# Turning the row maxima of an attention loop as float32 and splitting them from PSUM

### What does this kernel compute?

```python
q = (hidden @ Wq).reshape(b, s, 32, 16)
kv = hidden @ Wkv
k, v = kv[..., :16], kv[..., 16:]
scores = jnp.einsum('bqhd,bkd->bhqk', q, k) * 16 ** -0.5
bias = slopes[:, None, None] * (pos[None, None, :] - pos[None, :, None])
scores = jnp.where(causal, scores + bias, -jnp.inf)
attn = jax.nn.softmax(scores, axis=-1)
out = jnp.einsum('bhqk,bkd->bqhd', attn, v).reshape(b, s, h)
return out @ Wo
```

### What was edited?

The maxima are turned by TensorE as raw float32. VectorE then takes the high part, the middle part and the rest from PSUM, and GpSimd the low part. The constant is now in the mask that is loaded. The turn stands behind the second scores of an even step, where it stood behind the step's product with the values, and VectorE's work on it stands behind the second mask of that step.

```diff
--- before.py
+++ after.py
@@ -101,6 +101,7 @@
         "causal": hidden.astype(np.float32),
         "late": bf16_bits(np.stack([hidden[:, P:].T] * 2, 1)),
         "ident16": bf16_bits(np.eye(P)),
+        "causal_top": (hidden - 60 * np.log(2.0)).astype(np.float32),
         "slope_rows": slope_rows(), "key_rows": key_rows(),
         "pair_rows": np.concatenate([np.ones((2, P)), [[0], [-1]]], 1).astype(np.float32),
         "cos": cos, "sin": sin,
@@ -197,7 +198,6 @@
     PW = 2 * TB + 2 * P
     VW = 3 * HD0 + 1
     E0, E1 = 6, 7
-    TOP = float(4 * 15 * np.log(2.0))
 
 
     y = keep("y0", [P, BT, D], F32)
@@ -246,9 +246,8 @@
     ident16 = sb("ident16", [P, P], BF16)
     scrap = sb("scrap0", [P, 2, SW], BF16)
     neg_max = sb("neg_max0", [P, 2, 8], F32)
-    nm_parts = sb("nm_parts0", [P, 2, PARTS, 8], BF16)
-    nm_rest = sb("nm_rest0", [P, 8], F32)
-    nm_rows = sb("nm_rows0", [PARTS * 8, 2, P], BF16)
+    nm_rest = sb("nm_rest0", [8, 2, P], F32)
+    nm_rows = sb("nm_rows0", [8, 2, PARTS, P], BF16)
     prob = sb("prob0", [P, 3, PW], F32)
     prob_hi = sb("prob_hi0", [P, 4, PW], F16)
     prob_lo = sb("prob_lo0", [P, 4, PW], F16)
@@ -359,13 +358,13 @@
         hs = slice(4 * g % H0, 4 * g % H0 + 4)
         for n in range(PARTS):
             sp.dma_start(q_aug[KS + n:KS + n + 1, hs, :].rearrange("p h (a n) -> p (h a) n", a=BT),
-                         nm_rows[8 * n:8 * n + 8, g % 2, :]).then_inc(nm_in[g % 2], 16)
+                         nm_rows[:, g % 2, n, :]).then_inc(nm_in[g % 2], 16)
 
     def sync_consts(act):
         act.dma_start(q_aug[ROWS:KS, :, :], dram["slope_rows"].bitcast(BF16)).then_inc(small_in, 16)
         for n in range(2):
             act.dma_start(k_aug[n][ROWS:KX, :], dram["key_rows"].bitcast(BF16)).then_inc(small_in, 16)
-        act.dma_start(causal[:, :], dram["causal"]).then_inc(small_in, 16)
+        act.dma_start(causal[:, :], dram["causal_top"]).then_inc(small_in, 16)
         act.dma_start(late[:, :, :], dram["late"].bitcast(BF16)).then_inc(small_in, 16)
         act.dma_start(ident16[:, :], dram["ident16"].bitcast(BF16)).then_inc(small_in, 16)
         act.dma_start(gate_w[:, :, :], dram["gate_w"]).then_inc(small_in, 16)
@@ -403,6 +402,10 @@
         pl.wait_ge(q_mid, b * JT + j + 1)
         pl.tensor_tensor(q_stage[j % 2][:, 2, :], q_rest[j % 2][:, :], q_stage[j % 2][:, 1, :], ALU.subtract).then_inc(q_lo, 1)
 
+    def pool_max(pl, g):
+        pl.wait_ge(nm_split, 3 * g + 3)
+        pl.tensor_tensor(nm_rows[:, g % 2, 2, :], nm_rest[:, g % 2, :], nm_rows[:, g % 2, 1, :], ALU.subtract).then_inc(nm_out, 1)
+
     def pool_prob_lo(pl, p):
 
         pl.wait_ge(hi_out, p + 1)
@@ -435,6 +438,8 @@
 
     def pool_step(pl, i):
         b, s = divmod(i, PAIRS)
+        if i >= 3 and i % 2 == 1 and i // 2 <= GROUPS:
+            pool_max(pl, i // 2 - 1)
         if finishing(b - 2) and s == 1:
             ln3.inverse(pl, (b - 2) * BT + 1, minus_half)
         if within(b + 2) and s in (4, 8):
@@ -689,36 +694,24 @@
         dve.wait_ge(s_done, g + 1)
         group = i // 2
         if group >= 2 and i % 2 == 0 and x == 0:
-            dve.wait_ge(nm_split, 4 * (group - 1))
+            dve.wait_ge(nm_turned, group - 1)
         for qb, (c0, c1) in enumerate(((0, P), (P, SW))):
             n = (i % 2 * 2 + x) * 2 + qb
             dve.tensor_tensor_reduce(scrap[:, x, c0:c1], ps[x][:, c0:c1], causal[:, 2 * P - (c1 - c0):2 * P],
                                      -1.0, 3e38, ALU.add, ALU.min, neg_max[:, group % 2, n:n + 1]).then_inc(masked, 1)
 
-    def dve_max_high(dve, g):
-
-        raw, high = neg_max[:, g % 2, :], nm_parts[:, g % 2, 0, :]
-        dve.wait_ge(masked, 8 * g + 8)
-        if g >= 2:
-            dve.wait_ge(nm_turned, g - 1)
-        dve.tensor_scalar(high, raw, TOP, None, ALU.add).then_inc(nm_split, 1)
-        dve.wait_ge(nm_split, 4 * g + 1)
-        dve.scalar_tensor_tensor(nm_rest[:, :], raw, TOP, high, ALU.add, ALU.subtract).then_inc(nm_split, 1)
-
-    def dve_max_low(dve, g):
-
-        mid, low = (nm_parts[:, g % 2, n, :] for n in (1, 2))
-        dve.wait_ge(nm_split, 4 * g + 2)
-        dve.tensor_copy(mid, nm_rest[:, :]).then_inc(nm_split, 1)
-        dve.wait_ge(nm_split, 4 * g + 3)
-        dve.tensor_tensor(low, nm_rest[:, :], mid, ALU.subtract).then_inc(nm_split, 1)
-
-    def dve_max_out(dve, g):
-
+    def dve_max(dve, g):
+
+        raw, high, mid = ps[5][0:8, 0:P], nm_rows[:, g % 2, 0, :], nm_rows[:, g % 2, 1, :]
         dve.wait_ge(nm_turned, g + 1)
         if g >= 2:
             dve.wait_ge(nm_in[g % 2], 16 * PARTS * (g // 2))
-        dve.tensor_copy(nm_rows[:, g % 2, :], ps[5][0:PARTS * 8, 0:P]).then_inc(nm_out, 1)
+        dve.tensor_copy(high, raw).then_inc(nm_split, 1)
+        dve.wait_ge(nm_split, 3 * g + 1)
+        dve.tensor_tensor(mid, raw, high, ALU.subtract).then_inc(nm_split, 1)
+        if g >= 2:
+            dve.wait_ge(nm_out, g - 1)
+        dve.tensor_tensor(nm_rest[:, g % 2, :], raw, high, ALU.subtract).then_inc(nm_split, 1)
 
     def dve_o(dve, g):
 
@@ -813,17 +806,13 @@
         if b == 0 and s in (3, 7, 11, 13):
             dve_merge(dve, (3, 7, 11, 13).index(s))
         splits = i >= 2 and i % 2 == 0 and i // 2 <= GROUPS
-        if i >= 3 and i % 2 == 1 and i // 2 <= GROUPS:
-            dve_max_out(dve, i // 2 - 1)
-        if splits:
-            dve_max_high(dve, i // 2 - 1)
         if i < STEPS:
             dve_mask(dve, i, 0)
-        if splits:
-            dve_max_low(dve, i // 2 - 1)
         norm, n = dve_stats(dve, b, s)
         if i < STEPS:
             dve_mask(dve, i, 1)
+        if splits:
+            dve_max(dve, i // 2 - 1)
         if norm is not None:
             norm.moments(dve, n)
         if finishing(b - 2) and s == 1:
@@ -929,14 +918,13 @@
 
     def pe_max(pe, g, i):
 
-        pe.wait_ge(nm_split, 4 * g + 4)
+        pe.wait_ge(masked, 8 * g + 8)
         if g:
-            pe.wait_ge(nm_out, g)
+            pe.wait_ge(nm_split, 3 * g)
         if oT_before(i):
             pe.wait_ge(oT_out, 2 * oT_before(i))
         pe.wait_ge(v_out, v_before(i))
-        pe.matmul(ps[5][0:PARTS * 8, 0:P], nm_parts[:, g % 2, :, :].rearrange("p s n -> p (s n)"), ident16[:, :], start=True, stop=True)\
-          .then_inc(nm_turned, 1)
+        pe.transpose(ps[5][0:8, 0:P], neg_max[:, g % 2, :], ident[:, :]).then_inc(nm_turned, 1)
 
     def pe_late(pe, p, part):
 
@@ -977,7 +965,7 @@
     def pe_oT(pe, b, c, i):
 
         pe.wait_ge(o_norm, b * 8 + 2 * c + 2)
-        pe.wait_ge(nm_out, min((i - 1) // 2, GROUPS))
+        pe.wait_ge(nm_split, 3 * min((i - 1) // 2, GROUPS))
         pe.wait_ge(v_out, v_before(i))
         if oT_before(i):
             pe.wait_ge(oT_out, 2 * oT_before(i))
@@ -1025,12 +1013,12 @@
             pe_late(pe, p, 0)
         if i < STEPS:
             pe_scores(pe, i, 1)
+        if i >= 2 and i % 2 == 0 and i // 2 <= GROUPS:
+            pe_max(pe, i // 2 - 1, i)
         if 0 <= p < STEPS:
             pe_late(pe, p, 1)
         if 0 <= i - LV < STEPS:
             pe_pv(pe, i - LV)
-        if i >= 2 and i % 2 == 0 and i // 2 <= GROUPS:
-            pe_max(pe, i // 2 - 1, i)
         pe_beside(pe, i, b, s)
 
     def pe_beside(pe, i, b, s):
@@ -1040,7 +1028,7 @@
         if within(b) and s == 13:
             pe_oT(pe, b, 0, i)
         if within(b + 1) and s == 7:
-            pe.wait_ge(nm_out, (i - 1) // 2)
+            pe.wait_ge(nm_split, 3 * ((i - 1) // 2))
             if oT_before(i):
                 pe.wait_ge(oT_out, 2 * oT_before(i))
             pe_v(pe, b + 1)
```

### What does the profiler show before the change?

How to read it: one execution, slowest core, us unless ns; L and a number is a source line. 1 busy time by engine, 2 the same in 40 slices (tenths; PEclk the granted TensorE clock), 3 DMA queues, 4 the chain that set the end, 5 groups by cost and what they waited for, 6 DMA issues and landing times.

```text
span 1272.8 us, 22871 instructions
## 1 busy us (share of the span) xinstructions
PE 1108.4 (87%) x7400; PEld 956.2 (75%) x7400; DVE 795.1 (62%) x2357; ACT 602.9 (47%) x1441; POOL 603.9 (47%) x656
## 2 busy tenths in 40 slices
PE   3666777767677999999999999999999987999996
PEld 3345555545577899999898989998989965888884
DVE  3677777877667656565656566666565777244446
ACT  3244554544345566656565666666665542111110
POOL 1355665655345345444553545344535443444444
PEclk9688888887888999999999999999999988999998
DMA  7101010100210011000100111001000010111101
GB/s 247 49 30 46 26 57 16 62 25 2 96 51 34 2 50 34 27 24 33 49 33 0 49 33 49 0 33 49 33 0 1 2 50 25 50 50 48 35 17 66
DMA packets 36919, 50.37 MB, mean 40 GB/s; under 512 B 4835, under 2 KB 26225, under 8 KB 35827
## 3 DMA queue, kind: packets, MB, share of 16 engines
q1 hardware_dynamic: 36240, 49.27, 11.4%
q10 hardware_dynamic: 614, 0.29, 0.1%
HBM read 44.10 MB, written 5.24 MB: 39 GB/s over the span
## 4 chain that ended last, share of the span: by engine, by line
PE 58%; DVE 8%; ACT 4%; issue 3%; POOL 1%; DVEq 0%; ACTq 0%; POOLq 0%
PE bank L165 19%; PE bank L166 18%; PE bank L167 18%; PE bank L1441 2%; ACT prob L1610 1%; DVE q_sum L1711 1%; DVE q_sum L1706 1%; ACT q_rot L1577 1%; ACT q_rot L1576 1%; DVE pT_lo L1742 1%; DVE turn_tok L1229 1%; DVE post_six L1211 1%; DVE XT_lo L1299 1%; DVE acc L1229 0%; POOL prob L1887 0%
## 5 line engine op out<-in xcount | busy, mean ns | idle before, releaser
L165 PE MATMUL bank<-XT_hi,w_hi 128*128 128x256 f32 x768 | 221.9, 289 | 4.4 <-DVE XT_lo L1299 4.4
L166 PE MATMUL bank<-XT_lo,w_hi 128*128 128x256 f32 x768 | 218.6, 285 | 0.0
L167 PE MATMUL bank<-XT_hi,w_lo 128*128 128x256 f32 x768 | 218.4, 284 | 0.0
L165 PEld LDWEIGHTS bank<-XT_hi,w_hi 128*128 128x128 f32 x768 | 147.2, 192 | 4.6 <-DVE XT_lo L1299 4.6
L167 PEld LDWEIGHTS bank<-XT_hi,w_lo 128*128 128x128 f32 x768 | 147.0, 191 | 0.0
L166 PEld LDWEIGHTS bank<-XT_lo,w_hi 128*128 128x128 f32 x768 | 146.9, 191 | 0.0
L1610 ACT ACTIVATE prob<-prob,neg_max 128x128 f32<-128x128 f32 (+1 forms) x256 | 113.3, 445 | 67.3 <-DVE neg_max L1730 67.3
L411 POOL TENSOR_TENSOR prob_lo<-prob,prob_hi 128x768 f16<-128x768 f32 x64 | 105.9, 1656 | 78.3 <-ACT prob_hi L560 78.1
L1887 POOL TENSOR_SCALAR prob<-prob,row_inv 128x128 f32<-128x128 f32 (+1 forms) x256 | 137.6, 555 | 4.6 <-DVE row_inv L1738 4.6
L1879 POOL TENSOR_TENSOR q_rot<-q_rot,sin 128x512 f32<-128x512 f32 x64 | 82.3, 1287 | 86.3 <-ACT q_rot L1577 86.3
L165 PE MATMUL bank<-wo_hi,oT_hi 128*128 128x512 f32 x256 | 107.1, 418 | 5.0 <-DVE q_sum L1706 3.1
(11 more groups left out here) (193 smaller groups left out, 3294.2 us busy)
## 6 DMA issues: line engine op xcount, KB each, us to landing
wo_raw<-in_wo_dram SPq DMA_DIRECT2D x9, 1024.0 KB, 4.8
ffn_raw<-in_ffn_w_dram SPq DMA_DIRECT2D x11, 768.0 KB, 4.3
w_raw<-in_w_dram SPq DMA_DIRECT2D x8, 1024.0 KB, 6.2
q_aug<-q_bounce SPq DMA_DIRECT2D x112, 64.0 KB, 2.3
w_raw<-in_w_dram SPq DMA_DIRECT2D x8, 512.0 KB, 4.3
q_bounce<-q_stage SPq DMA_DIRECT2D x16, 192.0 KB, 2.0
X<-in_x_dram SPq DMA_DIRECT2D x4, 512.0 KB, 9.1
out_dram<-X SPq DMA_DIRECT2D x8, 256.0 KB, 2.0
```

Source lines behind the costliest of these rows:

```text
L165: pe.matmul(out, lh, rh, start=first, stop=False)
L166: pe.matmul(out, lh, rl, start=False, stop=False)
L167: return pe.matmul(out, ll, rh, start=False, stop=last)
```

### How long did it take before?

| what | value |
|---|---|
| time of 3 executions, median (lowest to highest) | 1278.4 us (1277.8 to 1280.25) |
| the profiled execution, its time and its span | 1274.93 us, 1272.8 us |
| TensorE busy | 1108.4 us (87%) |
| VectorE busy | 795.1 us (62%) |
| ScalarE busy | 602.9 us (47%) |
| GpSimd busy | 603.9 us (47%) |
| mean granted clock of TensorE | 0.937 of full speed |
| GpSimd, split of one step's probabilities (`pool_prob_lo`) | 1656 ns each, 64 times |

### What was expected?

No engine is full in layer 0's loop; TensorE's 71.4 us wait for VectorE's row maxima was taken to be on the path. Of 71 us, 25 return, leaving 46 us saved: 1,233 us, range 1,212 to 1,256.

### Faster or slower?

The edit saved 3.7% of the run time.

The changed kernel took 1231.7 us (median of 4 executions, 1229.99 to 1234.48), against 1279.33 us for the kernel before on the same chip. The ratio is 0.9631, with a 95% interval of 0.961 to 0.9652: 47.6 us less. The profiled execution took 1229.99 us with a span of 1228.2 us.

A forecast was written before the change was run, and what follows sets the result against it.

The forecast's parts named there:

- That wait is on the path: Layer 0's head-pair loop: TensorE's 71.4 us in 30 waits for VectorE's row maxima delay queued projections, next scores and VectorE's next masks.
- the new turn waits for nothing that the second scores of its step haven't waited for already: Turn of the raw maxima on TensorE: it needs only the masks of the step before, so the 71.4 us wait falls away.
- VectorE's terms: Per group VectorE loses five operations, 2,238 ns, and gains three PSUM reads, about 816 ns: 45 us less over 32 groups.
- The returning waits: TensorE in layer 0's loop: about a third of 71 us, 25 us, returns as waits for masks, output sums and arriving maxima.
- the granted clock, left out of the sum: Fewer long TensorE stops may lift the clock, 0.79 to 0.91 in the loop's stretches; counted only in the lower bound.
- The feared delay of the maxima: Low part queues behind GpSimd's 1.66 us split; every group's second scores wait over 2.5 us; then about 1,290 us.

### Why the time was forecast well and the reason was wrong

The forecast was 1,233 us and the kernel took 1231.7 us. The sum behind it was this: TensorE's wait of 71.4 us at the turn of the row maxima disappears, about a third of it returns as shorter waits, and 46 us remain. The total came out; the step that says what the 46 us come from failed, and two terms of the sum were off in opposite directions, so the near hit is in good part luck.

**The main cause is VectorE's work, which four small operations in SBUF made long.** In the layer's loop VectorE was the engine TensorE waited for, and the split of the row maxima cost it 60.4 us in four operations, of which their shortest instances would make 19.4 us. The rest was spent standing still while GpSimd worked: every instance of over 0.3 us ended 0.01 to 0.03 us behind the end of a GpSimd operation. The new split reads PSUM, is never held (at most 280 ns an operation), and takes 26.2 us in all. Put back into the changed kernel with nothing waiting for them, the four operations gave 1270.95 us: 39 of the 48 us were lost. Putting back TensorE's wait without them gave 1236.72 us, a loss of 5 us. With both it was 1282.27 us, and the kernel before took 1280.23 us beside it; the wait costs 11 us while VectorE is slow.

**The step "That wait is on the path" failed.** The prediction took the largest wait of TensorE for the cause. It was where TensorE happened to meet a late VectorE. Without it, but with the old work, TensorE waited 31.7 us for masks and 28.3 us for output copies instead. With the turn moved back behind the product with the values the kernel took 1232.34 us; the waits moved from the turn to the product. The plainest case is the kernel before with GpSimd's split of the probabilities cut from 768 columns to 8: it kept all four operations and the wait, 41.3 us of it, and took 1234.14 us. The four operations took 962 ns a group there instead of 1,886. That edit takes work from GpSimd too, but TensorE had waited only 4.4 us for GpSimd's low parts.

**That the new turn waits for nothing that the second scores of its step haven't waited for already failed as well.** It waits for the masks of the step before, as said, but also for the guard on PSUM bank 5, which it shares with the turned outputs. VectorE frees that bank at the start of the same step, and in the middle of TensorE's step that can be late: one turn waited 5.25 us, and of the 31 us that all turns waited at least 26 were for this. The five longest came behind a normalisation of VectorE that lasted 2.59 to 3.56 us. The Trainium skill's page "PSUM — Partial Sum Buffer", section "PSUM bank collisions raise a hardware error", says that the guard must go by bank and partition quadrant and not by address; no run here leaves the guard out.

**VectorE's terms were right in size and incomplete.** The three reads of PSUM were put at 816 ns and took 279 + 273 + 269 = 821 ns; 45 us of work less were expected, and 69.1 - 26.2 = 43 us are gone from these operations. Two things were missed. The old durations of 368 to 534 ns weren't their own length: their shortest instances took 116 to 166 ns. Four operations that are never held (batch statistics over 8 columns, 110 to 170 ns each) in the same places cost 12 us instead of 39. And the normalisations, which the change doesn't touch, grew from 21.0 to 41.9 us, so that VectorE's busy time fell by 21.7 us. They didn't grow because the old split was gone: with it put back they took 41.7 us. With the low part on VectorE they took 27.7 us.

**The returning waits were put too low, and the granted clock, left out of the sum, made up for it.** A third of the wait, 25 us, was to return. Between the first turn and the last TensorE's idle time fell from 80.3 to 52.1 us, 28 us and not 46, as if 43 of the 71 us had returned. The other 21 us are TensorE's own: its busy time there fell from 189.8 to 168.7 us for nearly the same matmuls, with a granted clock of 0.83 of full speed before and 0.90 after; a scores matmul of 256 columns took 313 ns on average before and 285 ns after. No run holds the clock fixed, so it isn't shown how much of this comes of the shorter stops.

**The feared delay of the maxima didn't come, another cost did.** The fear was that the low part, now done by GpSimd, would bring the maxima late to the augmented queries. TensorE waited 3.8 us in 4 waits for them to land. But with the low part on VectorE instead of GpSimd the kernel took 1224.35 us, so the low part on GpSimd costs 7 us. Why is open; VectorE's normalisations were shorter in that run, but its profiled execution took 1230.77 us, the longest of its five, so the trace does not show the gain.

### What carries over to other kernels?

The largest wait names the engine that is late, not the wait that has to go: before a wait is priced in full, ask what that engine still owes behind it, and put its work and the wait back one at a time. Compare the shortest instance of a small VectorE operation with its mean; a mean of three times the shortest says that the operation is held, and an operation that reads PSUM may do the same work without it. When a forecast adds up waits only, look at what the granted clock does to the busy time as well: here it was 21 of 49 us. A shorter GpSimd operation can be worth as much as a shorter VectorE one: here cutting the GpSimd operation short, with low parts left out, gave 1234.14 us, and replacing the VectorE operations gave 1231.7 us.

### What did the runs show of the hardware?

A VectorE operation of 8 columns can last eight times its own length while GpSimd works. The copy of 158 ns at its shortest took up to 1,261 ns in the kernel before, and GpSimd's split takes 1,656 ns. Held at times were the `tensor_scalar` over 8 and 512 columns, the copy within SBUF and the split's operations with two inputs in SBUF. Never held were the batch statistics (674 to 696 ns over 512 columns in three kernels), a `tensor_scalar` of a single column (153 to 156 ns) and the reads of PSUM (260 to 281 ns over 8x128), although 43 of the 96 reads of the changed kernel began while a GpSimd operation ran. The Trainium skill's page "SBUF — State Buffer", section "Who interferes with whom", says that VectorE shares its second port pair with GpSimd, and that the one that starts first has it for the whole instruction. By the same section copies and `tensor_scalar` can take this pair, if their operands allow the two-port modes, and an operation with two inputs in SBUF meets GpSimd's reads there. The runs agree, 54.4 us for the four old operations and 20.9 us for the four light ones.

One hold can span several GpSimd operations. A normalisation that takes 525 ns at its shortest took 3.56 us while GpSimd did three operations in a row, and the longest took 4,143 ns; in the kernel before, where GpSimd waited 78.1 us for the next probabilities to split instead of 28.4 us, the longest took 1,459 ns.
